# Head-expanded keys and values: written by ScalarE from PSUM in place of GpSimd from staging copies

## The edit

The staging tiles go. For batches 1 to 3 ScalarE writes each of the 4 head copies of the keys from PSUM, with the head's mask column as its scale (batch 0's keys stay with VectorE). The values are written by 4 copies of 32 rows each, into tiles whose other entries GpSimd has zeroed once; `VBD` has 3 buffers, so that the values of batch 3 wait for the value sum of batch 0, and GpSimd clears and fills the ones of three buffers at the start.

```diff
-        QT, K_ch = sb("QT", [P, 2, G, S]), sb("K_ch", [P, 2, S])
+        QT = sb("QT", [P, 2, G, S])
         KM = sb("KM", [P, 2, HG, KW])
-        V_c, VBD = sb("V_c", [P, 2, NB, W]), sb("VBD", [P, 2, NB, XD, G])
+        VBD = sb("VBD", [P, 3, NB, XD, G])
         tg = sb("tg", [P, B, 2, T * H])
         GQT, GKT = sb("GQT", [P, B, T, P]), sb("GKT", [P, B, NL])
         GKBD = sb("GKBD", [P, 2, LH, NL])
...
             nc.gpsimd.memset(KM[:, :, :, 0:W], 0.0).then_inc(ones_ready, 1)
+            nc.gpsimd.memset(VBD[:, 0], 0.0).then_inc(vzeros_ready, 1)
             pool.wait_ge(pool_ready, 3)
 
...
-
-            def expand_keys(b):
-                pool.wait_ge(k_ready, b)
-                if b >= 2:
-                    pool.wait_ge(s_done[3], b - 1)
-                nc.gpsimd.tensor_tensor(KM[:, b % 2, :, W:KW], bc(K_ch[:, b % 2], [P, HG, S], 1),
-                                        bc(C["head_scale"], [P, HG, S], 2), ALU.mult).then_inc(km_ready, 1)
-
-            def expand_values(b):
-                pool.wait_ge(v_ready, b + 1)
-                if b >= 2:
-                    pool.wait_ge(pv_done, b - 1)
-                nc.gpsimd.tensor_tensor(VBD[:, b % 2, :, 0:W].rearrange("p n (h d) g -> p n h (d g)", h=HG),
-                                        bc(V_c[:, b % 2], [P, NB, HG, W], 2),
-                                        bc(C["quad"], [P, NB, HG, W], 1, 3), ALU.mult).then_inc(vbd_ready, 1)
 
             def whole_experts_1(b):
...
             expand_latent_keys(0)
             for b in range(3, B):
                 inverse_std(LN1, b)
-            expand_keys(1)
-            expand_values(0)
-            for k in range(2):
+            for k in range(1, 3):
+                nc.gpsimd.memset(VBD[:, k], 0.0).then_inc(vzeros_ready, 1)
+            pool.wait_ge(vzeros_ready, 3)
+            for k in range(3):
                 nc.gpsimd.tensor_copy(VBD[:, k, :, W:XD], bc(C["quad"], [P, NB, HG, G], 1, 3)).then_inc(ones_ready, 1)
             expand_latent_keys(1)
-            expand_values(1)
             for i in range(B + 1):
                 if i + 2 < B:
-                    expand_keys(i + 2)
                     expand_latent_keys(i + 2)
                 if i >= 1:
                     inverse_std(LN2, i - 1)
-                if i + 2 < B:
-                    expand_values(i + 2)
                 if B - 2 <= i < B:
                     whole_experts_1(i - (B - 2))
 
@@ -347,11 +330,15 @@
                 if b == 0:
                     act.wait_ge(zeros_ready, 2)
                 else:
-                    if b >= 3:
-                        act.wait_ge(km_ready, b - 1)
-                    nc.scalar.copy(K_ch[:, k], QK_BANK[b][:, S:2 * S]).then_inc(k_ready, 1)
-                if b >= 2:
-                    act.wait_ge(s_done[3], b - 1)
+                    if b == 1:
+                        act.wait_ge(ones_ready, 1)
+                        act.wait_ge(const_loaded, 16)
+                    else:
+                        act.wait_ge(s_done[3], b - 1)
+                    for h in range(HG):
+                        last = nc.scalar.activation(KM[:, k, h, W:KW], QK_BANK[b][:, S:2 * S], ACT.Identity,
+                                                    scale=C["head_scale"][:, h:h + 1])
+                    last.then_inc(km_ready, 1)
                 for g in range(G):
                     rows = slice(W * g, W * g + W)
                     last = nc.scalar.copy(QT[rows, k, g, :], QK_BANK[b][rows, 0:S])
...
             def front_values(b):
-                k = b % 2
+                k = b % 3
                 act.wait_ge(v_done, b + 1)
-                if b >= 2:
-                    act.wait_ge(vbd_ready, b - 1)
-                nc.scalar.copy(V_c[:, k].rearrange("p n x -> p (n x)"), V_BANK[b][:, 0:S]).then_inc(v_ready, 1)
+                act.wait_ge(vzeros_ready, min(b + 1, 3))
+                if b >= 3:
+                    act.wait_ge(pv_done, b - 2)
+                for h in range(HG):
+                    rows = slice(W * h, W * h + W)
+                    last = nc.scalar.copy(VBD[rows, k, :, HD * h:HD * (h + 1), :].rearrange("p n d g -> p n (d g)"),
+                                          V_BANK[b][rows, 0:S].rearrange("p (n x) -> p n x", x=W))
+                last.then_inc(vbd_ready, 1)
                 nc.scalar.activation(tg[:, b].rearrange("p k n -> p (k n)"), V_BANK[b][:, S:S + T * 2 * H], ACT.Tanh,
                                      scale=0.5).then_inc(tg_ready, 1)
 
...
@@ -890,7 +882,7 @@
                     pe.wait_ge(p_ready[q], b + 1)
                 pe.wait_ge(vbd_ready, b + 1)
                 if b == 0:
-                    pe.wait_ge(ones_ready, 4)
+                    pe.wait_ge(ones_ready, 5)
                 for t in range(T):
                     for g in range(G):
                         o = (G * t + g) * XD
@@ -900,7 +892,7 @@
                                 if before > blk:
                                     continue
                                 last = mm(TB[0][W * q:W * q + W, o:o + XD], PT[:, g, before, W * blk:W * blk + W],
-                                          VBD[:, b % 2, blk - before, :, g], start=(before == 0),
+                                          VBD[:, b % 3, blk - before, :, g], start=(before == 0),
                                           stop=(before == 1 or blk == 0), skip_group_check=True)
                 last.then_inc(pv_done, 1)
```

More of the change, by code:

```diff
@@ L182, in adaln_block @@
         x_loaded = sems("x_loaded", B)
-        (pool_ready, ones_ready, zeros_ready, warm_ready, silu_exp, silu_ready, mod_done, mod_ready, ga_ready, ga_spread, GA_ready,
+        (pool_ready, ones_ready, zeros_ready, vzeros_ready, warm_ready, silu_exp, silu_ready, mod_done, mod_ready, ga_ready, ga_spread, GA_ready,
          gate_bd_ready, wg_done, wg_ready, masks_ready, w_out_ready) = (sem(n) for n in (
-             "pool_ready", "ones_ready", "zeros_ready", "warm_ready", "silu_exp", "silu_ready", "mod_done", "mod_ready", "ga_ready",
+             "pool_ready", "ones_ready", "zeros_ready", "vzeros_ready", "warm_ready", "silu_exp", "silu_ready", "mod_done", "mod_ready", "ga_ready",
              "ga_spread", "GA_ready", "gate_bd_ready", "wg_done", "wg_ready", "masks_ready", "w_out_ready"))
@@ L192, in adaln_block @@
         s_done, t_done = sems("s_done", 4), sems("t_done", 4)
-        (hT_ready, hp_ready, k_ready, q_ready, v_ready, tg_ready, gq_ready, gk_ready, km_ready, vbd_ready, gkbd_ready,
+        (hT_ready, hp_ready, q_ready, tg_ready, gq_ready, gk_ready, km_ready, vbd_ready, gkbd_ready,
          gvbd_ready, lmx_ready, lat_low, pl_ready, lrec_ready, rem_n_ready, rec_ready, gate_rec_ready,
          a_loc_ready, rem_g_ready, att_ready, attT_ready, yga_ready, x1_ready, h2T_ready, hid_summed) = (sem(n) for n in (
-             "hT_ready", "hp_ready", "k_ready", "q_ready", "v_ready", "tg_ready", "gq_ready", "gk_ready", "km_ready",
+             "hT_ready", "hp_ready", "q_ready", "tg_ready", "gq_ready", "gk_ready", "km_ready",
              "vbd_ready", "gkbd_ready", "gvbd_ready", "lmx_ready", "lat_low", "pl_ready", "lrec_ready", "rem_n_ready",
```

## The computation

```python
h = _layernorm(x) * (1 + ca) + sa
Q, K, V = (h @ w).reshape(Bx, Sx, 16, 8)           # for wq, wk, wv
sc = einsum('bhnid,bhnjd->bhnij', Qb, Kw) / sqrt(8)   # Kw: window before and own window, masked
local = softmax(sc) @ Vw
rem = softmax(GQ GK^T / sqrt(8), masked) @ GV @ r_out_w
out = sigmoid(Q . gate_local_w) * local + sigmoid(Q . gate_remote_w) * rem
x = x + ga * (out @ w_out)
h = _layernorm(x) * (1 + cb) + sb
g = (relu(h @ gate_w1.T + gate_b1) @ gate_w2.T + gate_b2).mean(over the sequence)
x = x + gb * (gelu(h @ (W1 + sum_e g_e TW1_e).T + mb1) @ (W2 + sum_e g_e TW2_e).T + mb2)
```

## Where the time went without the edit

| | |
|---|---|
| time, median of 3 runs | 133.31 us (132.2 to 133.69) |
| span of the profiled execution (slowest core) | 131.1 us |
| spans of all 8 cores | 125.3 to 131.1 us |
| PE busy | 115.1 us (88%) |
| DVE busy | 89.7 us (68%) |
| ACT busy | 46.7 us (36%) |
| POOL busy | 50.8 us (39%) |
| chain that ended last | PE 65%, DVE 13%, DMA 9%, issue 8%, ACT 2% |

### Profiler output for the unedited kernel

The page is one execution under the profiler, slowest core; times in us unless marked ns, Lnnn a source line. Parts: engine busy times, 40 slices in busy tenths (PEclk is TensorE's granted clock), DMA queues, the critical chain, the costliest instruction groups (busy, mean ns, idle before and its releaser), DMA issues.

```text
span 131.1 us, 4329 instructions; the slowest of 8 cores (125.3 to 131.1 us)
## 1 busy us (share of the span) xinstructions
PE 115.1 (88%) x1849; PEld 74.2 (57%) x1849; DVE 89.7 (68%) x202; ACT 46.7 (36%) x118; POOL 50.8 (39%) x72
## 2 busy tenths in 40 slices
PE   6829999539999989799998999999676999999981
PEld 2316656215967657578465784688521847564550
DVE  0518699914417899637999478999998965674921
ACT  3010936122860034850333503365361015224160
POOL 8506259920800412810500799408998020000000
PEclk9975799986999999999999999999997569999999
DMA  2989999960000000000000000000000001001011
GB/s 57 196 225 413 319 265 343 310 240 10 0 5 0 5 0 8 0 5 5 3 5 0 0 5 0 5 0 5 8 0 0 0 0 43 3 0 40 0 45 40
DMA packets 2755, 8.54 MB, mean 65 GB/s; under 512 B 432, under 2 KB 1712, under 8 KB 2224
## 3 DMA queue, kind: packets, MB, share of 16 engines
q1 hardware_dynamic: 2304, 7.86, 19.8%
q10 hardware_dynamic: 432, 0.40, 0.9%
HBM read 7.73 MB, written 0.52 MB: 63 GB/s over the span
## 4 chain that ended last, share of the span: by engine, by line
PE 65%; DVE 13%; DMA 9%; issue 8%; ACT 2%; DVEq 0%
PE SC L843 8%; DMA const_in<-in_const_pack 7%; PE TB L1043 7%; PE SC L1003 7%; PE TB L860 5%; PE TB L902 5%; PE SC L1030 4%; DVE W_part L577 3%; PE MB L877 3%; DVE gate_rec L690 3%; PE TB L804 3%; DMA cT<-in_cT 2%; PE SC L831 2%; DVE mx L517 2%; PE MB L922 2%
## 5 line engine op out<-in xcount | busy, mean ns | idle before, releaser
L843 PE MATMUL SC<-KM,QT 128*32 128x256 f32 x256 | 18.2, 399 | 0.0
L517 DVE TENSOR_REDUCE mx<-SC 128x8 f32<-128x512 f32 x16 | 10.9, 682 | 4.6 <-PE SC L843 4.6
L277 POOL TENSOR_TENSOR VBD<-V_c,const_in 128x1024 f32<-128x1024 f32 x4 | 7.6, 1892 | 14.4 <-PE TB L902 14.4
L444 ACT ACTIVATE PT<-TB 128x512 f32<-128x512 f32 x16 | 8.8, 597 | 8.5 <-PE TB L860 8.5
L524 DVE TENSOR_TENSOR SL<-SC,mx 128x512 f32<-128x512 f32 x16 | 11.1, 692 | 0.5
L1003 PE MATMUL SC<-TW,Gd 128*32 128x512 f32 x80 | 11.0, 631 | 0.0
L270 POOL TENSOR_TENSOR KM<-K_ch,const_in 128x1024 f32<-128x1024 f32 x3 | 5.7, 1893 | 13.3 <-ACT K_ch L352 13.3
L577 DVE SCALAR_TENSOR_TENSOR W_part<-TW_whole,g_rows,W_part 128x512 f32<-128x512 f32 x12 | 10.5, 879 | 0.4
L250 POOL TENSOR_TENSOR ve<-mv,eps_row 128x2 f32<-128x2 f32 x8 | 1.6, 195 | 22.6 <-DVE mv L481 22.6
L902 PE MATMUL TB<-VBD,PT 128*32 128x36 f32 x480 | 9.7, 246 | 0.0
L902 PEld LDWEIGHTS TB<-VBD,PT 128*32 128x32 f32 x480 | 9.2, 124 | 0.9 <-issue 0.4
(11 more groups left out here) (173 smaller groups left out, 234.4 us busy)
## 6 DMA issues: line engine op xcount, KB each, us to landing
TW<-in_TW_rows SPq DMA_DIRECT2D x1, 2048.0 KB, 15.6
TW_whole<-in_TW_whole SPq DMA_DIRECT2D x2, 1024.0 KB, 21.2
TW<-in_TW_rows SPq DMA_DIRECT2D x1, 1024.0 KB, 17.2
ffn_in<-in_ffn_pack SPq DMA_DIRECT2D x1, 606.0 KB, 10.0
attn_in<-in_attn_pack SPq DMA_DIRECT2D x1, 545.0 KB, 7.4
x_all<-in_x_rows SPq DMA_DIRECT2D x4, 128.0 KB, 8.0
out_rows<-x_all SPq DMA_DIRECT2D x4, 128.0 KB, 1.9
const_in<-in_const_pack ACTq DMA_DIRECT2D x1, 288.0 KB, 9.2
```

Of the source, the lines that this page charges most:

```text
L444: nc.scalar.activation(PT[:, q].rearrange("p k s -> p (k s)"), TB[q % 2][:], ACT.Exp).then_inc(p_ready[q], 1)
L517: nc.vector.tensor_reduce(mx[:, q, :], SC[q][:].rearrange("p (h j) -> p h j", h=8), AX.X, ALU.max).then_inc(mx_ready[q], 1)
L843: last = mm(SC[g][W * q:W * q + W, 4 * HALF * t:4 * HALF * (t + 1)].rearrange("p (h j) -> p h j", h=4), QT[:, b % 2, g, o:o + W], KM[:, b ...
```

## A guess before measuring

The prediction took TensorE to bound the kernel where the change acts. From 133.3 us it added 3.6 (transpose waits, batches 2 and 3) and 0.3 (batch 1), subtracted 1.0 (VectorE relief): 136.2 us, range 133.9 to 138.2.

## Timing with the edit

The edit cost 3.7% of the run time.

| | before | after |
|---|---|---|
| time, median of 5 runs each | 133.31 us | 138.83 us |
| ratio, 95% interval | | 1.037 [1.025, 1.049] |
| span of the profiled execution (slowest core) | 131.1 us | 136.7 us |
| median span of a core in the profiled execution | 126.8 us | 134.0 us |
| ACT busy / POOL busy | 46.7 / 50.8 us | 54.6 / 41.0 us |

The change is slower by 3.7%, about 4.9 us; the two medians alone differ by 5.5 us. The direction was forecast; 136.2 us was too little.

What follows compares the result with a forecast made beforehand.

Steps and rivals of the forecast that it cites:

- The direction: Whole kernel: slower by over 1% was given a chance of 0.70, within 1% 0.18, faster by over 1% 0.12.
- TensorE bounds these iterations, and every bank that is freed late costs it idle time: First batches, 15 to 75 us: TensorE runs almost without a gap, waiting about 1 us plus a 3.5 us issue stretch.
- ScalarE's added work, 1.1 us for each of keys and values: ScalarE's PSUM copies: one key and one value copy become four each, adding 1.1 us each, scaled ones perhaps 1.5.
- The price of the waits, 1.8 us in each of two iterations: Score transposes, batches 2 and 3: the late second bank idles TensorE 1.5 us, about 1.8 with exponentials; 3.6 us together.
- GpSimd's value expansion slows VectorE's gate product, and little of that comes back: Batches 0 and 1: gate product 1.66 us beside the expansion, 0.47 without; TensorE regains at most 1.0 us of 2.4.
- The delay of the first batches is swallowed by the loading stretch: Batch 1: third score group up to 1.9 us later, mostly swallowed by the 3.5 us issue stretch; 0.3 us counted.
- The sum: Whole kernel: 133.3 + 3.6 + 0.3 - 1.0 = 136.2 us.
- The strongest way to the other side: Copies cost TensorE only 1 us, VectorE's 2.4 us return whole: about 131.9 us; faster by over 1% given 0.12.

## Review

### Why the direction was right and the size was not

**Main cause, as the runs show it.** The kernel works through its batches in iterations; each iteration begins behind a value sum (the matmuls that apply the softmax weights to the values) and ends with the next one. ScalarE now takes about 2.4 us longer (4.7 us in place of 2.3) to empty the two PSUM banks that the projections share with the score transposes, and TensorE, which had hardly any idle time there, waits: 1.54 and 1.13 us in iteration 1 on every core; in iteration 0, 0.7 to 1.1 us for the second bank and up to 0.5 us for the first. Behind these waits its clock falls to 1.2 GHz for a while on most cores. With ScalarE's added copies alone put into the kernel before (written to a tile that nobody reads at that time) the ratio was 1.037 [1.025, 1.049], 1.030 by the medians of all executions, without the gain on VectorE that the change has; the whole change gave 1.037 and 1.041. With matmuls filling most of the waits of the changed kernel, and ScalarE no faster, the ratio fell from 1.037 to 1.011 [1.004, 1.018]: about 3.4 us of 133.3, of which 1.6 us stand in iteration 1, where the clock now held on all 8 cores. So the waits are the cause, and about half of their price in the changed kernel or more (1.6 of 3.5 us in iteration 1, 3.4 of 4.9 us in the time) is the clock behind them. The split is not fixed, as these counts of one profiled execution each show:

| kernel | TensorE's waits at the score transposes of iteration 1, us | cores of 8 with a granted clock below 1.00 between transposes and value sum, iteration 0 | the same, iteration 1 |
|---|---|---|---|
| before | none | 2 | 0 |
| after | 1.5 + 1.1 | 5 | 7 |
| after, second execution | 1.5 + 1.1 | 6 | 5 |
| keys alone moved to ScalarE | 0.9 to 1.4 | 1 | 0 |
| values alone moved to ScalarE | 0.4 + 1.1 | 1 | 1 |
| after, with matmuls filling the waits | 0.3 left | 4 | 0 |
| before, with ScalarE's added copies | 0.8 to 1.3, + 1.0 | 3 | 1 |

In the last of these the loss is made of the waits (iteration 1 19.9 us against 17.8, the first value sum 0.8 us later) and of a longer last part (38.9 against 37.3 us at the median), which is the clock in another place.

Point by point:

- **TensorE bounds these iterations, and every bank that is freed late costs it idle time: right.** After the change 4.1 us of waits stand at the score transposes on the slowest core, where there were none.
- **ScalarE's added work, 1.1 us for each of keys and values: right.** Four scaled key copies took 1.57 us and four value copies 1.49 us, in place of 0.37 us each.
- **The price of the waits, 1.8 us in each of two iterations: the step that failed.** It counted idle time and took TensorE's work behind it at full clock. On the core that kept its clock, iteration 1 grew from 17.8 to 19.7 us. These 1.9 us are close to the 1.8 forecast, but partly by luck: the forecast counted one wait of 1.5 us, for the second bank, and the trace has two, 1.54 us for the first bank and 1.13 for the second; of their 2.7 us, 0.4 us is offset by what VectorE gave back and about 0.4 us replaces an earlier short wait. The median core grew to 21.3 us: 1.6 us more, with the granted clock at 0.56 in a 3 us stretch behind the waits (slowest core). In iteration 0 the part from the first transposes to the value sum grew by 2.5 us at the median, from 6.5 to 9.0, and by 0.9 us on the cores that lost least, which kept their clock; the others had it at 0.67 to 0.82. Term by term: forecast 3.6 us for both iterations; measured 6.0 us (3.5 and 2.5), of which 3.2 us lie above the cores that kept their clock or lost least. With the keys moved alone no core of 8 lost its clock in iteration 1, and with the values alone one did; with both, 7 of 8 did, and 5 of 8 in a second execution. That fits two halves of 1.009 [0.995, 1.022] and 0.997 [0.989, 1.005] that make a whole of 1.037 [1.025, 1.049]; but with the added copies alone, whose waits are nearly as long, one core did, so how often such waits cost the clock is not pinned down.
- **GpSimd's value expansion slows VectorE's gate product, and little of that comes back: right.** The product fell from 1.66 to 0.19 us, further than the 0.47 us that the forecast took from a later batch. VectorE saves 2.9 us over two batches. Of this iteration 2 returned 0.7 us (16.4 to 15.7 us), and the 0.4 us wait of iteration 1 went away inside its balance: 1.1 us, where 1.0 was forecast.
- **The delay of the first batches is swallowed by the loading stretch: not contradicted.** TensorE's first score transposes began 0.6 us later (33.4 to 34.0 us at the median; 0.3 forecast), and with the first two batches put back to GpSimd the kernel took 137.8 us against 137.3 for the changed kernel on the same chip. The two later clearings of value tiles held VectorE for 1.8 us at 17.6 us, which the forecast did not have; with the values alone, which has them too, the first value sum starts no later than before (40.2 us).
- **The sum.** It came out too low because of the price of the waits. Forecast: 3.6 + 0.3 - 1.0 = 2.9 us. Measured up to the fourth value sum, on the median core of one execution: 2.7 us to the first value sum, then + 3.5 - 0.7 = 5.5 us; the time grew by 4.9 us. To the end the median core grew by 7.2 us (126.8 to 134.0), with 1.6 us in the last part. The time is that of the slowest core, and in the kernel before the slowest was already one with a late loading stretch and a lowered clock (131.1 us against a median of 126.8), which leaves it less to lose than the median core; that reading is argued from one execution.
- **The strongest way to the other side**, that TensorE's fullness is elastic and VectorE's 2.9 us come back whole, did not hold for the change as made. With the values alone, where TensorE waits 1.1 us in one place and 0.4 us in another, the 0.7 us of iteration 2 and the wait that vanished in iteration 1 were enough to cancel the cost at the median core: the ratio was 0.997, or 1.011 by the medians of all executions.

What stays open: the part from the fourth value sum to the end is 36.3, 37.3 or 38.9 us in every kernel, with a granted clock of 1.00, 0.95 or 0.91, and which one a core gets changes between executions. The median went from 37.3 to 38.9 us after, and was 37.6 us in the second execution; whether the change shifts these odds is not settled. Nor is the share of the waits in iteration 0's fall of the clock: before, with no wait at its transposes, 2 cores of 8 have it too, and with the waits filled it stayed on 4, on three of which the clock was already down when the first score transposes began.

### What to carry to other kernels

Moving work to an engine with idle time is not free when that engine is the one that empties a PSUM bank: read who waits for the bank's last reader, and add the new work to that wait. When TensorE is nearly full, price a new wait of a microsecond or more twice: once as idle, and once as the work behind it at 1.2 GHz, and look at all cores, since the same wait costs the clock on some and not on others. Two such waits close together can cost what each alone does not, so test the halves of a change before dropping it: here the values alone cost nothing by one measure and 1% by another.

### What the runs showed of the hardware

- A GpSimd operation can hold a small VectorE instruction until it ends. The gate product on 128x32, two SBUF operands, took 1.66 us beside GpSimd's 1.89 us value product, in the kernel before and in both experiments that kept that product (keys alone, ScalarE's work alone), and 0.19 us without it. GpSimd's product in the kernel before, core 5, beside the gate product that ran from 44.65 to 46.31 us:

```profile
44.37 1.89 POOL L277 TENSOR_TENSOR VBD<-V_c,const_in 128x1024 f32<-128x1024 f32 x1 [8.03 <-PE TB L902]
```

  It also happens with a clear. VectorE, then GpSimd, timeline after, core 0:

```profile
17.36 0.17 DVE L627 SCALAR_TENSOR_TENSOR gb_size<-gb_sign,gb_in 128x4 f32<-128x4 f32 x1
17.57 1.96 DVE L628 TENSOR_SCALAR gb_size<-gb_size 128x4 f32<-128x4 f32 x1
```

```profile
17.45 2.05 POOL L292 MEMSET VBD<- 128x1152 f32 x2
```

  A tensor_scalar on 128x4, 0.17 us in the kernel before, took 1.96 us, until the second clearing ended at 19.50 us. The Trainium skill, "SBUF — State Buffer", section "SBUF: two separate sides", says that VectorE and GpSimd share one pair of ports as an exclusive lock for certain VectorE instructions, among them those with two SBUF inputs beside a GpSimd operation that reads SBUF. The gate product agrees with that.
- One execution in this study ran at 200 us on every core, with a granted clock of 1.00 in the records although the score matmuls took 655 ns each in place of about 400; VectorE's and ScalarE's instructions kept their length (a softmax subtraction 0.69 us in both). It was left out of the comparison of times.
